# Routed rows written straight to their token's place, 24 shared tiles first, and the mixing spread over three engines

## What was changed

- Each row gets a 257th word ahead of its 256 features: the number of its place in the output order. The rows are scattered with it (the words of the first choice are written in, the rows scattered, then those of the second), so a slot tile brings with it where each of its results belongs. VectorE converts these words to integers (`dest`), and the results of a routed tile are written by GpSimd with one indirect write (1 KB a row) to the place of token and choice. Empty slots carry numbers of spare rows.
- The two rows of a token then lie side by side, and a group of four tiles is read by one plain 1 MB load. There are five buffers for it, four of them in the space of `x3`, which is no longer needed then.
- `HEAD` is 24 in place of 16: 24 shared tiles, 72 routed, 8 shared.
- Mixing: VectorE multiplies and adds the first choice, GpSimd the second, VectorE takes the statistics and ScalarE normalises. The mixing takes one group a tile rather than one group a pair of tiles, and the last loops are unrolled.
- The first loads of the middle phase are issued inside the last image's work instead of before it; the expert weights are loaded one expert an iteration over eight iterations, and the shared expert's weights after them.

```diff
@@ -278,6 +278,15 @@
             stack_loads(0, g, True)
         sp.wait_ge(rows_in, 64)
         mrow_load(0, 0)
+
+        def next_stage():
+            sp.dma_start(arena[:, :], a["mid_table"]).then_inc(next_in, 16)
+            heads = o_dram.rearrange("(b c q) (j r) t -> b c (q j) r t", b=B, c=KC, r=VW)[0]
+            inverse = rec_dram.rearrange("b (c h) (o t) -> b c h o t", c=KC, o=1)[0]
+            for c in range(KC):
+                sp.dma_start(io[:, 0, L * c:L * c + L], heads[c][:, 0:HD, :]).then_inc(next_in, 16)
+                sp.dma_start(io[:, 1, L * c:L * c + L], inverse[c].to_broadcast((H // KC, HD, L))).then_inc(next_in, 16)
+            sp.dma_start(io[:, 2, :].rearrange("p (t d) -> p t d", t=KT), a["x"][0].rearrange("(i p) d -> p i d", p=P)).then_inc(next_in, 16)
...
@@ -302,6 +311,8 @@
             o_store(NQ * b + 1)
             if not last:
                 max_stack_loads(b + 1, 1, False)
+            else:
+                next_stage()
             if not first:
                 rec_store(b - 1)
...
                 sp.wait_ge(rec_out, 16 * b)
 ...
             row(b, False, False)
-        sp.dma_start(arena[:, :], a["mid_table"]).then_inc(next_in, 16)
-        heads = o_dram.rearrange("(b c q) (j r) t -> b c (q j) r t", b=B, c=KC, r=VW)[0]
-        inverse = rec_dram.rearrange("b (c h) (o t) -> b c h o t", c=KC, o=1)[0]
-        for c in range(KC):
-            sp.dma_start(io[:, 0, L * c:L * c + L], heads[c][:, 0:HD, :]).then_inc(next_in, 16)
-            sp.dma_start(io[:, 1, L * c:L * c + L], inverse[c].to_broadcast((H // KC, HD, L))).then_inc(next_in, 16)
-        sp.dma_start(io[:, 2, :].rearrange("p (t d) -> p t d", t=KT), a["x"][0].rearrange("(i p) d -> p i d", p=P)).then_inc(next_in, 16)
         row(B - 1, False, True)
         o_store(NQ * B - 1)
         sp.wait_ge(o_out, 16 * NQ * B)
...
 
         def clear_slots(b):
 
-            n = slots_dram.shape[0] // P // B
-            pool.dma_start(slots_dram.rearrange("(b j p) d -> b p j d", p=P, b=B)[b],
-                           zeros[:, :, :].to_broadcast((P, n, D))).then_inc(zero_done, 16)
+            n = slots_dram.shape[0] // P // B // SPARE
+            if isinstance(b, int) and b == 0:
+                pool.wait_ge(zero_done, 16)
+            for j in range(n):
+                pool.dma_start(slots_dram.rearrange("(b j s p) d -> b j p s d", p=P, b=B, s=SPARE)[b][j],
+                               blank[:, :, :]).then_inc(zero_done, 16)
 
         def near_low():
...
+        pool.dma_start(blank[:, :, 0], a["spare_rows"], allow_slow_non_contiguous=True).then_inc(zero_done, 16)
         pool.wait_ge(near_exp_done, 1)
...
         def body(i):
-            if isinstance(i, int) and i == 3:
+            if isinstance(i, int) and i == 10:
                 for dst, src, s in loads_behind[:4]:
                     pool.dma_start(dst, src).then_inc(s, 16)
-            if not isinstance(i, int):
+            if not isinstance(i, int) or 2 <= i < 2 + E1:
                 for dst, src, s in loads_behind[4:]:
-                    pool.dma_start(dst[:, bass.ds(2 * i - 8, 2)], src[:, bass.ds(2 * i - 8, 2)]).then_inc(s, 16)
+                    pool.dma_start(dst[:, bass.ds(i - 2, 1)], src[:, bass.ds(i - 2, 1)]).then_inc(s, 16)
             if active("A", i):
                 if not (isinstance(i, int) and i == 0):
                     pool.wait_ge(o_in, 32 * KC * i)
...
@@ -1407,7 +1414,9 @@
 BITS = E1.bit_length() - 1
 
 ROUTED = TOP * TT + E1
-HEAD = TT // 2
+HEAD = 24
+ROW_W = D + 1
+SLOTS = 5
 TILES = TT + ROUTED
 PAIRS = TILES // 2
...
@@ -1443,20 +1453,23 @@
     couple = sb("couple", [1, ROUTED // 2 + 3])
     triple = sb("triple", [1, ROUTED // 2 + 1])
     near_experts = sb("near_experts", [1, ROUTED // 2 + 1], I32)
-    xrow = sb("xrow", [P, 2, D])
+    xrow = sb("xrow", [P, 2, ROW_W])
+    dest = sb("dest", [P, ROUTED], I32)
     xT = sb("xT3", [P, KC, P])
     pre = sb("pre", [P, F1])
     hid = sb("hid3", [P, F1])
     hT = sb("hT3", [P, FC, P])
     yrow = sb("yrow", [P, 2, D])
-    got = io[:, 0:2, :].rearrange("p a (t k d) -> p (a t) k d", k=TOP, d=D)
-    mix = io[:, 2, :].rearrange("p (t d) -> p t d", t=GROUP)
+    in_x3 = x3[:, :, :].rearrange("p i d -> p (i d)")[:, 0:(SLOTS - 1) * GROUP * TOP * D].rearrange(
+        "p (s t k d) -> p s t k d", s=SLOTS - 1, t=GROUP, k=TOP)
+    in_io = io[:, 0:2, :].rearrange("p a (t k d) -> p (a t) k d", k=TOP, d=D)
+    got = [in_x3[:, s] for s in range(SLOTS - 1)] + [in_io]
     stats = sb("stats3", [P, GROUP, 6])
     mv = sb("mv3", [P, GROUP, 2])
     lnv = sb("lnv3", [P, GROUP])
     rstd = sb("rstd3", [P, GROUP])
     eps = sb("eps3", [P, 1])
-    result = sb("result", [P, GROUP, D])
+    shift = sb("shift3", [P, GROUP])
     weights_k = sb("weights_k", [P, TOP, TT])
 
     ps_x = ctx.enter_context(nc.psum_tensor("ps_x", [P, L], F32))
...
@@ -1539,16 +1556,17 @@
             body(p + 1, R0P + 2, of_tile[2:])
         single(R1P, R1P)
         single(R1P + 1, R1P + 1)
-        with eng.Fori(R1P + 2, PAIRS - 1) as p:
-            single(p, R1P + 2)
-        single(PAIRS - 1, PAIRS - 1)
-        single(PAIRS, PAIRS)
+        for p in range(R1P + 2, PAIRS + 1):
+            single(p, p)
 
 
     @block.sync
     def _(sp):
 
         def x_load(par, src):
+            sp.dma_start(xrow[:, par, 1:D + 1], src).then_inc(x_in[par], 16)
+
+        def slot_load(par, src):
             sp.dma_start(xrow[:, par, :], src).then_inc(x_in[par], 16)
 
         def row_tile(t):
...
+            sp.dma_start(x3[:, bass.ds(GROUP * c, GROUP), 1:D + 1],
                          x3_dram.rearrange("(i p) d -> p i d", p=P)[:, bass.ds(GROUP * c, GROUP), :]).then_inc(x3_in, 16)
 
         x3_load(0)
 
-        def loads(p, to_routed, base):
+        def loads(p, from_routed, to_routed, base):
 
...
+                if from_routed:
+                    sp.wait_ge(dest_done, n - 2 - HEAD + 1)
+                    sp.sem_inc(waits_carried, 1)
                 sp.wait_ge(x_full, 2 * p + par + 1)
-                n = 2 * p + 2 + par
-                src = slots_dram[bass.ds((n - HEAD) * P, P), :] if to_routed else x3_dram[bass.ds((n - base) * P, P), :]
-                x_load(par, src)
-
-        def stores(p):
-
-            for par in range(2):
-                n = 2 * p + par
-                sp.wait_ge(y_free, n + 1)
-                sp.dma_start(y_dram[bass.ds((n - HEAD) * P, P), :], yrow[:, par, :]).then_inc(y_out[par], 16)
+                if to_routed:
+                    slot_load(par, slots_dram[bass.ds((n - HEAD) * P, P), :])
+                else:
+                    x_load(par, x3_dram[bass.ds((n - base) * P, P), :])
+
+        pairs_of_rows = y_dram[SPARE * P:, :].rearrange("(i p k) d -> p i k d", p=P, k=TOP)
+
+        def got_load(g):
+            s = g % SLOTS
+            if g >= SLOTS:
+                sp.wait_ge(slot_moved[s], 32)
+            sp.dma_start(got[s], pairs_of_rows[:, GROUP * g:GROUP * g + GROUP]).then_inc(slot_moved[s], 16)
 
         def result_store(g):
             sp.wait_ge(result_done, g + 1)
-            sp.dma_start(out[bass.ds(g, 1)].rearrange("g t p d -> p (g t) d"), result[:, :, :]).then_inc(result_out, 16)
+            sp.dma_start(out[g].rearrange("t p d -> p t d"), got[g % SLOTS][:, :, 0, :]).then_inc(slot_moved[g % SLOTS], 16)
 
         def head_loads(p):
-            loads(p, False, 0)
-            sp.wait_ge(x3_in, 16 * (p + 1))
-            x3_load(p + 1)
-
-        assert TT // GROUP == R0P
-        with sp.Fori(0, R0P // 2 - 1) as p:
+            loads(p, False, False, 0)
+            for c in range(2):
+                sp.wait_ge(x3_in, 16 * (2 * p + c + 1))
+                x3_load(2 * p + c + 1)
+
+        with sp.Fori(0, TT // GROUP // 2 - 1) as p:
             head_loads(p)
+        loads(TT // GROUP // 2 - 1, False, False, 0)
+        sp.wait_ge(x3_in, 16 * (TT // GROUP - 1))
+        x3_load(TT // GROUP - 1)
         sp.dma_start(b1[:, 0:E1, :], a["rb1"].to_broadcast((P, E1, F1))).then_inc(tables_in, 16)
         sp.dma_start(b2[:, 0:E1, :], a["rb2"].to_broadcast((P, E1, D))).then_inc(tables_in, 16)
-        with sp.Fori(R0P // 2 - 1, R0P - 1) as p:
-            head_loads(p)
-        sp.wait_ge(scattered, 16 * TOP * TT)
-        loads(R0P - 1, True, 0)
-        loads(R0P, True, 0)
+        with sp.Fori(TT // GROUP // 2, R0P - 1) as p:
+            loads(p, False, False, 0)
+        for h in range(2):
+            sp.wait_ge(moved[h], 16 * (TT // 2))
+        sp.wait_ge(scattered, 16 * TT)
+        loads(R0P - 1, False, True, 0)
+        loads(R0P, True, True, 0)
         with sp.Fori(R0P + 1, R1P - 1) as p:
-            loads(p, True, 0)
-            stores(p - 1)
-        loads(R1P - 1, False, ROUTED)
-        stores(R1P - 2)
-        loads(R1P, False, ROUTED)
-        stores(R1P - 1)
-        loads(R1P + 1, False, ROUTED)
-        with sp.Fori(R1P + 2, PAIRS - 1) as p:
-            loads(p, False, ROUTED)
```

(218 more changed lines are left out.)

2 lines of the change are left out of this document (removed).

## The computation

```python
def _L1_ffn_ref(hidden, router_w, router_b, sw1, sb1, sw2, sb2, rw1, rb1, rw2, rb2):
    ...
    router_probs = jax.nn.softmax(flat @ router_w + router_b, axis=-1)
    topk_probs, topk_idx = jax.lax.top_k(router_probs, TOP_K)            # 2 of 8
    weights = jnp.zeros_like(router_probs).at[jnp.arange(T)[:, None], topk_idx].add(topk_probs)
    sh = jax.nn.gelu(flat @ sw1 + sb1, approximate=False)                # D 256 -> H 512
    shared_out = (sh @ sw2 + sb2) / N_SHARED
    h1 = jax.nn.gelu(jnp.einsum('td,edh->teh', flat, rw1) + rb1[None], approximate=False)
    expert_out = jnp.einsum('teh,ehd->ted', h1, rw2) + rb2[None]
    mixed = jnp.einsum('ted,te->td', expert_out, weights)
    return (shared_out + mixed).reshape(b, s, d)
...
x = _layernorm(x + _L1_ffn_ref(x, ...), axis=-1)
```

## Baseline

| | |
|---|---|
| time, median of three runs | 1349.77 us (1349.15 to 1352.27) |
| time of the profiled execution | 1349.52 us |
| its span in the trace | 1347.9 us |
| mean granted TensorE clock | 0.933 |
| busy: TensorE, VectorE, ScalarE, GpSimd | 1173.8, 781.7, 570.2, 434.7 us |
| expert phase's first up-projection starts | 861.98 us |
| last gathers landed (chain of waits) | 1339.6 us |

### Its profile

One profiled execution on the slowest core, in us unless ns is written; L12 is line 12 of the kernel. 1 busy time (PEld: TensorE's weight loads), 2 busy tenths in 40 slices (PEclk: granted clock), 3 DMA queues, 4 the chain that ended last, 5 costly groups with the idle time before them and its releaser, 6 DMA issues. The chain is left out here.

```text
span 1347.9 us, 23552 instructions
## 1 busy us (share of the span) xinstructions
PE 1173.8 (87%) x6708; PEld 799.3 (59%) x6709; DVE 781.7 (58%) x1839; ACT 570.2 (42%) x882; POOL 434.7 (32%) x374
## 2 busy tenths in 40 slices
PE   4599999999999885798888996784999999999885
PEld 3354555555555434687777875452666666666553
DVE  4577787787777733687787774531222222222487
ACT  3066676767667671232222222221333333333353
POOL 4043544446444344412332110377100000000575
PEclk8588999999999996899899998787999999999897
DMA  7945967969679823243223000473121221112454
GB/s 151 113 69 114 149 124 132 158 129 139 131 130 162 221 54 121 93 125 108 81 87 99 16 16 32 138 279 124 52 65 62 66 62 62 62 63 69 121 174 140
DMA packets 89131, 144.63 MB, mean 107 GB/s; under 512 B 13616, under 2 KB 53680, under 8 KB 87616
## 3 DMA queue, kind: packets, MB, share of 16 engines
q1 hardware_dynamic: 78880, 107.32, 37.0%
q0 software_dynamic: 10208, 36.78, 8.7%
HBM read 65.94 MB, written 44.30 MB: 82 GB/s over the span
## 5 line engine op out<-in xcount | busy, mean ns | idle before, releaser
L621 DVE TENSOR_REDUCE mx<-ps_ring 128x1 f32<-128x512 f32 x512 | 325.5, 685 | 100.6 <-PE ps_ring L477 96.3
L577 ACT ACTIVATE probs<-ps_sc 128x1024 f32<-128x1024 f32 x256 | 255.2, 1025 | 160.4 <-PE ps_sc L455 98.2
L477 PE MATMUL ps_ring<-km,qm 48*128 48x512 f32 x512 | 205.7, 482 | 26.6 <-DMA km<-qkhi 17.3
L1661 PE MATMUL ps_up<-expert_w,xT 128*128 (+1 forms) x416 | 201.7, 608 | 12.2 <-ACT xT L1717 12.2
L1677 PE MATMUL ps_y<-expert_w,hT 128*128 (+1 forms) x832 | 201.8, 386 | 3.2 <-ACT hT L1729 3.2
L455 PE MATMUL ps_sc<-qs,ks 64*128 64x256 f32 x1024 | 170.4, 308 | 20.5 <-DMA qs<-mneg 19.4
L477 PEld LDWEIGHTS ps_ring<-km,qm 48*128 48x128 f32 x512 | 99.3, 196 | 141.4 <-DVE mx L621 77.1
L371 POOL TENSOR_TENSOR probs<-probs,near_exp 128x512 f32<-128x512 f32 x96 | 122.7, 1281 | 155.2 <-ACT probs L577 155.2
L1642 POOL DMA_INDIRECT io<-routed_scratch,slot x64 | 62.5, 976 | 325.2 <-DMA routed_scratch<-yrow 305.6
L1677 PEld LDWEIGHTS ps_y<-expert_w,hT 128*128 128x128 f32 x832 | 153.3, 194 | 21.4 <-ACT hT L1729 3.7
L1813 DVE TENSOR_TENSOR pre<-ps_up,arena 128x512 f32<-128x512 f32 x104 | 71.9, 691 | 148.6 <-PE ps_up L1661 146.0
(11 more groups left out here) (216 smaller groups left out, 1661.0 us busy)
## 6 DMA issues: line engine op xcount, KB each, us to landing
slots_scratch<-zeros POOLq DMA_DIRECT2D x8, 1152.0 KB, 5.6
xrow<-slots_scratch SPq DMA_DIRECT2D x72, 128.0 KB
routed_scratch<-yrow SPq DMA_DIRECT2D x72, 128.0 KB, 1.7
qs<-qkhi SPq DMA_DIRECT2D x64, 128.0 KB, 5.8
ks<-qkhi SPq DMA_DIRECT2D x64, 128.0 KB, 6.6
o_scratch<-oT SPq DMA_DIRECT2D x32, 256.0 KB, 3.4
expert_w<-in_rw_dram POOLq DMA_DIRECT2D x8, 1024.0 KB, 7.1
xS<-in_xT_dram SPq DMA_DIRECT2D x8, 512.0 KB, 3.3
```

What stands on the lines that cost most here:

```text
L477: pe.matmul(ps_ring[:, bank, :], qm[side(e):side(e) + SUB + HD, 2 * q + jj, P * qt:P * qt + P], km[side(e):side(e) + SUB + HD, 2 * q + jj, ...
L577: act.activation(probs[:, kt, f, :], ps_sc[:, 2 * f:2 * f + 2, :].rearrange("p a b -> p (a b)"), ACT.Exp).then_inc(exp_done, 1)
L621: dve.tensor_reduce(mx[:, q % 2, c:c + 1], ps_ring[:, bank, :], AX.X, ALU.max, negate=True).then_inc(mx_done, 1)
L1661: m = pe.matmul(ps_up[:, par, :], xT[:, k, :], w1[:, e, k, :], start=k == 0, stop=k == KC - 1)
```

## Measured

The kernel now needs 1.3% less time.

The whole change takes 1334.44 us (median of 4 runs, 1331.04 to 1335.57) against 1351.02 us of the kernel before on the same chip (1349.15 to 1354.46): a ratio of 0.987, 95% interval 0.9841 to 0.9899. The profiled executions have spans of 1333.8 and 1347.9 us, so 14.1 us are to be explained.

What follows compares the result with a forecast made beforehand. Routed work was to end at 1251 - 3 - 22 + 8 x 4.1 = 1259 us; group 1 begins near 1286, GpSimd-paced mixing of seven groups adds 45, finishing 5: 1336 in span, 1338 timed. Predicted 1337 us, 1320 to 1352.

Steps and rivals of the forecast that it cites:

- that 3 us term: Attention's last row: issuing the constant table and next phase's first inputs after the second quad fills a DMA gap, 3 us.
- Head: Start of the expert phase: 24 shared tiles ahead outlast the scatters, removing 20 us of idleness and 2 of slow clock, 22 us.
- Tail: After the last routed tile: shrinks from 97 to about 77 us, with that tile 8 us later.
- The price of one GpSimd operation: Tail mixing: 0.65 us per 256-column operation, eight a group; with waits and other engines' turns 6.5 us a group.
- The strongest way to the other side: Tail: GpSimd's elementwise work costs about 9 us a group, seven groups 63 us, giving 1356 us; no separate chance given.
- The starving of the last tiles: Tail, part of the strongest way to the other side: serial hand-over of three engines starves TensorE; no separate size.

## Afterwards

### Why the prediction was right in its total and wrong in its parts

The main cause of the measured gain is not in the expert phase. It is that the loads of later phases no longer come in bursts while the running phase needs the DMA engines. With only those moves made to the kernel before (the expert weights one expert an iteration over eight iterations, where two were loaded in each of four, the shared experts' weights after them, and the middle phase's first loads issued inside the last image's work), it took 1330.0 us against 1351.4. With those moves taken out of the whole change, the rest took 1360.5 us, slower than before by 0.1 to 0.8%. With two expert loads of 512 KB an iteration in place of two of 1024 KB, the middle phase's own load of x landed after 8.8 us in place of 12.8.

- Early phases (attention and the middle phase): 3 us were booked, for the move of the middle phase's first loads only. The trace shows 19.8. This is the step that failed most: the spreading of the expert weights got no term at all. GpSimd's waits for its first loads in the middle phase fell from 65.6 to 50.6 us in 560 to 830 us. The sign was there to see: in the kernel before, GpSimd waited up to 17.2 us at a time for those loads. With the weights' move alone the kernel took 1338.0 us and that wait was 51.4 us, so it is worth some 13 us, and the first loads' move the other 7 or 8, where 3 were booked. The form of that 3 us term was right: the 3.4 us for which TensorE waited for a load in attention's last row are gone with it, and the middle phase's first projection starts at 508.0 us in place of 513.5.
- Head: the forecast was that with 24 shared tiles ahead the wait for the scatters vanishes, 22 us. It did vanish (TensorE is busy all of 920 to 940 us), but the way from routing to the last routed result grew by 18.0 us (403.0 to 421.0) where the 8 tiles moved ahead, at 4.10 us each, add 8 x 4.10 = 32.8, so the head gained 14.8 us and not 22. The missing part is a second stall that grew: the 3 MB of bias tables, two transfers issued back to back, stand ahead of a tile's load, which then took 16.27 us, and TensorE's waits for tile loads rose from 5.4 to 12.2 us. With the tables loaded one expert at a time they were 2.3 us, the way to the last routed result took 410.3 us, so the head gained 25.5, and the kernel took 1324.6 us. The Trainium skill, page "DMA: Bandwidth & Descriptors", section "Queues, rings and completion order", says that each DMA engine takes the descriptors of one ring in their order. By that rule a tile's load waits for what was issued before it on its queue; the 16.27 us agree, and so does the longest tile load of 5.6 us when the tables were cut in pieces.
- Tail: from the last routed tile's end to the end of the kernel 77 us were forecast and 83.2 measured (95.4 before; the forecast took 97, as it read the start of that tile's down-projection near 1251 as its end, which is 1252.5). GpSimd began the second of the eight groups of four tiles that are mixed there 27.9 us after that end (27 forecast), its seven groups took 46.5 us (45) and the end behind them 8.8 us (5). The form was right. The price of one GpSimd operation was not: 0.65 us was estimated for 256 columns, and the product with a column of weights takes 0.987 and the sum 0.724 us. The seven groups still came near because the estimate had added 1.3 us a group for waits, which GpSimd hardly had.
- The sum: in the whole expert phase 8 tiles moved ahead of the last routed result cost 32.8 us, the head gave 14.8 and the tail 12.3, so the phase is 5.7 us longer where it was forecast some 9 us shorter. The early phases gave 19.8 instead of 3. These two errors nearly cancel, so that the total came out right (1337 forecast, 1334.4 measured) is luck.
- The strongest way to the other side, nine microseconds of GpSimd work a group, did not come: its operations add up to 6.84 us a group, and seven groups took 46.5 us. The starving of the last tiles did come (TensorE waited 24.6 us for ScalarE's copy of x), and the place of the shift (VectorE's small product of a group's means and inverse deviations, for which ScalarE waits) isn't its cause: computed ahead of the next mixing, it left the expert phase at 503.8 us. That leaves the groups' loads and GpSimd's pace, which the chain shows and no run separates. The second group's load stands in the queue behind a tile's load that waits for the first group's mixing; this too is read from the chain and wasn't tried.
- Moving tiles back behind the routed ones is no cure. With 16 shared tiles on each side of the routed ones, and the mixing spread over pairs, the kernel took 1341.9 us: the last routed result came 17.4 us sooner in the expert phase than in the whole change, and the tail was 22.9 us longer, since each group and pair of tiles took 13.4 us.

### What to carry to other kernels

Mark the start of each phase in both traces before explaining a total: a diff that is nearly all in one phase can gain in another, and the phase it rewrites can lose. Here loads for later phases were best issued in small pieces spread over the running one, and a large piece ahead of a small load that an engine needs soon on the same queue cost some 10 us. When work is moved from behind the last dependent step to ahead of it, its whole duration is paid there; what it frees must be larger. Here the 8 tiles cost 32.8 us ahead of it, and the tail behind it fell by only 12.3.

### What was not expected of the hardware

- GpSimd's product of a 128x256 tile with a column of weights took 987 ns, more than its sum of two such tiles, 724 ns; VectorE's comparable one-input operation in the kernel before (subtract and multiply, 128x256) took 420 ns. Company on VectorE doesn't explain it: with 16 shared tiles on each side, one of GpSimd's products, from 1289.4 us, ran while VectorE stood still, and it and its three neighbours took 917 to 918 ns each. The Trainium skill, "GPSIMD Engine Reference", section 4.1 "Engine selection", calls GpSimd's one-input operations roughly line-rate and its two-input ones about 2 times slower than VectorE; here the one-input one is the slower of the two, at 2.4 times VectorE, and the measurement decides.
- VectorE's multiply-and-add of 128x256 took 482 ns on average in the tail of the kernel before and 567 ns (472 to 700) in the new tail, where GpSimd computes beside it. The Trainium skill, "GPSIMD Engine Reference", section 1 "Specifications", has the two share their SBUF interfaces, with contention where VectorE reads two SBUF inputs; the trace agrees in direction, though the tiles also lie elsewhere, so that the cause isn't shown.
- The expert phase repeated within 0.4 us in three profiled executions of kernels with the same work there (503.5, 503.8, 503.9 us), while the early phases, with equal work, started routing anywhere between 826.2 and 832.9 us.
